# An expert loop in laps of 24 tiles, route weights on GpSimd, and a summation with four slots

**Profiler page.** One profiled execution on the slowest core, in us unless ns is written; L12 is line 12 of the kernel. 1 busy time (PEld: TensorE's weight loads), 2 busy tenths in 40 slices (PEclk: granted clock), 3 DMA queues, 4 the chain that ended last, 5 costly groups with the idle time before them and its releaser, 6 DMA issues.

```text
span 1358.7 us, 20839 instructions
## 1 busy us (share of the span) xinstructions
PE 845.5 (62%) x5172; PEld 534.5 (39%) x5188; DVE 706.7 (52%) x1636; ACT 466.7 (34%) x1004; POOL 389.4 (29%) x394
## 2 busy tenths in 40 slices
PE   2448888887872299985777773213877878870000
PEld 1124555444531133322655562112666767750000
DVE  5366666665624244424566545798443444436343
ACT  2315666565631034432242320000555555540000
POOL 7500000000034111110111110001655555537775
PEclk7759999999996699995999987555888998885555
DMA  3655544445245747741221210000555555673443
GB/s 107 198 69 58 59 53 51 50 49 55 30 145 200 174 110 157 163 117 45 69 64 54 85 32 31 0 0 12 151 156 156 158 166 146 147 132 112 139 136 112
DMA packets 150597, 134.06 MB, mean 99 GB/s; under 512 B 58016, under 2 KB 136384, under 8 KB 150048
## 3 DMA queue, kind: packets, MB, share of 16 engines
q1 hardware_dynamic: 136784, 99.97, 32.4%
q0 software_dynamic: 12240, 33.44, 10.8%
q10 hardware_dynamic: 1536, 0.20, 0.1%
HBM read 92.95 MB, written 40.00 MB: 98 GB/s over the span
## 4 chain that ended last, share of the span: by engine, by line
PE 35%; issue 29%; DVE 13%; DMA 9%; POOL 6%; SPq 4%; ACT 2%; DVEq 1%; POOLq 0%; ACTq 0%
PE ps L1091 6%; PE ps L1103 5%; PE ps L866 4%; DMA step_region<-y_rows,step_region 3%; PE ps L1097 3%; DMA weights_region<-in_x 3%; DVE step_region L1672 3%; PE ps L996 2%; POOL step_region L1840 1%; DVE step_region L1631 1%; DVE step_region L1630 1%; PE ps L835 1%; PE ps L857 1%; PE ps L837 1%; SPq L475 1%
## 5 line engine op out<-in xcount | busy, mean ns | idle before, releaser
L1819 POOL DMA_INDIRECT step_region<-x_d,step_region x159 | 151.4, 952 | 235.0 <-DVE step_region L1642 180.6
L1347 DVE TENSOR_REDUCE weights_region<-ps 128x2 f32<-128x512 f32 x256 | 162.9, 683 | 57.6 <-PE ps L700 57.1
L1652 DVE COPY step_region<-ps 128x256 f32<-128x256 f32 x159 | 67.5, 425 | 156.4 <-PE ps L1097 153.6
L1091 PE MATMUL ps<-step_region 128*128 128x128 f32 x636 | 114.3, 308 | 52.7 <-issue 49.5
L1150 ACT ACTIVATE weights_region<-ps 128x1024 f32<-128x1024 f32 x128 | 129.0, 1023 | 38.0 <-PE ps L740 36.7
L1091 PEld LDWEIGHTS ps<-step_region 128*128 128x128 f32 x636 | 102.7, 216 | 81.8 <-issue 64.9
L700 PE MATMUL ps<-weights_region 96*128 96x256 bf16 x512 | 93.3, 293 | 63.8 <-DMA weights_region<-in_x 48.9
L1103 PE MATMUL ps<-weights_region,step_region 128*128 x318 | 109.7, 430 | 0.2 <-DVE step_region L1659 0.2
L1840 POOL DMA_INDIRECT step_region<-y_rows,step_region x96 | 96.5, 1005 | 41.7 <-issue 25.3
L1292 ACT ACTIVATE step_region<-weights_region 128x256 f32 x159 | 65.2, 410 | 122.0 <-DVE step_region L1624 74.9
L1747 POOL TENSOR_TENSOR weights_region<-weights_region 8x256 bf16<-8x256 f32 x32 | 20.0, 626 | 286.2 <-ACT weights_region L1136 286.2
(11 more groups left out here) (215 smaller groups left out, 1512.3 us busy)
## 6 DMA issues: line engine op xcount, KB each, us to landing
y_rows<-step_region SPq DMA_DIRECT2D x159, 128.0 KB
weights_region<-in_w SPq DMA_DIRECT2D x4, 2048.0 KB, 8.1
weights_region<-in_w SPq DMA_DIRECT2D x16, 512.0 KB, 4.0
step_region<-x_d SPq DMA_DIRECT2D x16, 256.0 KB, 3.5
step_region<-in_cond SPq DMA_DIRECT2D x16, 256.0 KB, 4.1
q_parts<-weights_region SPq DMA_DIRECT2D x24, 128.0 KB, 2.5
k_parts<-weights_region SPq DMA_DIRECT2D x24, 128.0 KB, 2.3
weights_region<-q_parts SPq DMA_DIRECT2D x16, 192.0 KB
```

The costliest lines, as they stand in the source:

```text
L1091: mm = pe.matmul(ps[:, HIDDEN + r % 2, 0:128], w1_now[:, r % 2, c * 128:(c + 1) * 128], x_turned[:, r % 2, c, :], start=c == 0, stop=c == ...
L1347: dve.tensor_reduce(neg_max[:, r % RING, :, h], ps[:, h % 2, :].rearrange("p (c t) -> p c t", c=KC), AX.X, ALU.max, negate=True).then_inc( ...
L1819: pool.indirect_dma_start(x_rows[:, r % AHEAD, :], None, x2_d, bass.IndirectOffsetOnAxis(ap=tile_token[:, r % AHEAD:r % AHEAD + 1], axis=0 ...
```

**Old kernel.**

| | before |
|---|---|
| time, median of 3 runs | 1367.6 us (1365.34, 1367.6, 1372.39) |
| the profiled execution, span from first to last instruction | 1358.7 us |
| PE (TensorE) busy | 845.5 us, 62% |
| DVE (VectorE) busy | 706.7 us, 52% |
| ACT (ScalarE) busy | 466.7 us, 34% |
| POOL (GpSimd) busy | 389.4 us, 29% |
| mean granted TensorE clock | 0.814 |

**Task.**

```python
# x2d: 2048 tokens x 256; 64 experts, 6 for each token
shared = relu2(x2d @ w_up_shared) @ w_down_shared
scores = sigmoid(x2d @ gate_w.T)
_, eidx = lax.top_k(masked, TOP_K)          # masked: scores + gate_bias, in the 4 best of 8 groups
w = jnp.take_along_axis(scores, eidx, axis=1)
w = w / (w.sum(axis=-1, keepdims=True) + 1e-20) * ROUTED_SCALE
route_w = zeros.at[arange(T)[:, None], eidx].set(w)
h = jnp.einsum('th,ehi->tei', x2d, w1_experts)      # 64 x 256 x 128
a = relu2(h) * route_w[:, :, None]
routed = jnp.einsum('tei,eih->th', a, w2_experts)   # 64 x 128 x 256
x = x + shared + routed
```

**Patch.** The expert loop runs in laps of 24 tiles, six in all; TensorE and ScalarE load 24 expert numbers at the head of a lap, and those of the tiles before and behind the laps with one load each. GpSimd picks the scores of the chosen experts by a product with the one-hot mask and six halving additions, while VectorE builds the token table; VectorE then normalizes them in five small operations, ahead of the first token index. SyncE loads all base rows (2 MB) in one transfer behind those operations, and the sums are formed in that buffer, one place for each image. The summation is written out for the 16 images instead of looped, with four slots for the gathered rows; the row numbers are taken where they lie, without a copy by VectorE.

```diff
--- before.py
+++ after.py
@@ -53,9 +53,13 @@
 OUT_RING = 3
 TILES = (B * C * TOP + E * 127) // 128
 FIRST_TILE = 4
-TILE_LAPS = (TILES - 2 - FIRST_TILE) // AHEAD
+LAP = 4 * AHEAD
+TILE_LAPS = (TILES - 2 - AHEAD - FIRST_TILE) // LAP
 LIST = TILES + 3 + AHEAD
 MOST = B * C // 128
+SUM_RING = 4
+FOLDS = 6
+WEIGHED = (FOLDS + 1) * (B // 4)
 
 
 def program(nc, x, cond, cwq, cwk, cwv, cb, awq, awkv, abq, abkv, ident, ident16, causal,
@@ -241,6 +245,7 @@
         slot_i = step_region.carve([C, B, TOP], I32)
         lane_i, tile_i = step_region.carve([C, B, TOP], I32), step_region.carve([C, B, TOP], I32)
         lane_f, tile_f = step_region.carve([C, B * TOP]), step_region.carve([C, B * TOP])
+        picked_w = step_region.carve([C, 4, TOP, E])
         assert step_region.taken <= AT_R
         step_region.taken = scratch
         picked = step_region.carve([C, 4, TOP, E])
@@ -259,11 +264,10 @@
         w1_now = step_region.carve([128, 2, T])
         tile_token = step_region.carve([128, AHEAD], U32)
 
-        base_e = step_region.carve([128, 2, T])
-        sum_e = step_region.carve([128, 2, T])
-        token_row = step_region.carve([128, 2, TOP], U32)
-        step_region.taken = one_hot_end
-        parts_e = step_region.carve([128, 2, TOP, T])
+        assert step_region.taken <= SUM_RING * TOP * T
+        step_region.taken = 0
+        parts_e = step_region.carve([128, SUM_RING, TOP, T])
+        sum_e = step_region.carve([128, B, T])
         assert step_region.taken <= AT_R
         w1_all = weights_region.all[:, 0:E * T].rearrange("p (e t) -> p e t", e=E)
         w2_all = weights_region.all[:, E * T:2 * E * T].rearrange("p (e t) -> p e t", e=E)
@@ -332,10 +336,9 @@
         d_out = [sem(f"d_out{k}") for k in range(OUT_RING)]
         go = sem("go")
 
-        e_idx, e_sum = sem("e_idx"), sem("e_sum")
-        e_rows = [sem(f"e_rows{k}") for k in range(2)]
-        e_base = [sem(f"e_base{k}") for k in range(2)]
-        e_out = [sem(f"e_out{k}") for k in range(2)]
+        weighed = sem("weighed")
+        e_sum, e_base, e_out = sem("e_sum"), sem("e_base"), sem("e_out")
+        e_rows = [sem(f"e_rows{k}") for k in range(SUM_RING)]
 
         block = ctx.enter_context(nc.Block())
 
@@ -388,31 +391,32 @@
             for t in range(-2, FIRST_TILE):
                 step(t, t)
             with engine.Fori(0, TILE_LAPS) as i:
-                for k in range(FIRST_TILE, FIRST_TILE + AHEAD):
-                    step(i * AHEAD + k, k)
-            for t in range(FIRST_TILE + TILE_LAPS * AHEAD, TILES + 1):
+                for k in range(FIRST_TILE, FIRST_TILE + LAP):
+                    step(i * LAP + k, k)
+            for t in range(FIRST_TILE + TILE_LAPS * LAP, TILES + 1):
                 step(t, t)
 
 
 
         def expert_steps(engine, step, shift):
-            registers = [engine.alloc_register(f"expert{k}") for k in range(AHEAD)]
+            registers = [engine.alloc_register(f"expert{k}") for k in range(LAP)]
 
             def experts(t, n):
                 engine.reg_load(registers[0:n], tile_expert[0:1, bass.ds(t, n)])
                 return [engine.snap(r, min_val=0, max_val=E - 1) for r in registers[0:n]]
 
-            def alone(t):
-                step(t, t, experts(t + shift, 1)[0] if tile_there(t + shift) else None)
-
-            for t in range(-2, FIRST_TILE):
-                alone(t)
+            def span(first, end):
+                at = max(first + shift, 0)
+                known = experts(at, min(end + shift, TILES) - at)
+                for t in range(first, end):
+                    step(t, t, known[t + shift - at] if tile_there(t + shift) else None)
+
+            span(-2, FIRST_TILE)
             with engine.Fori(0, TILE_LAPS) as i:
-                known = experts(i * AHEAD + FIRST_TILE + shift, AHEAD)
-                for k in range(FIRST_TILE, FIRST_TILE + AHEAD):
-                    step(i * AHEAD + k, k, known[k - FIRST_TILE])
-            for t in range(FIRST_TILE + TILE_LAPS * AHEAD, TILES + 1):
-                alone(t)
+                known = experts(i * LAP + FIRST_TILE + shift, LAP)
+                for k in range(LAP):
+                    step(i * LAP + FIRST_TILE + k, FIRST_TILE + k, known[k])
+            span(FIRST_TILE + TILE_LAPS * LAP, TILES + 1)
 
         def tile_there(t):
             return not isinstance(t, int) or 0 <= t < TILES
@@ -634,6 +638,10 @@
             sp.wait_ge(c_base_out, 16 * PAIRS)
 
 
+            sp.wait_ge(routed_to, 5)
+            sp.wait_ge(weighed, WEIGHED + 5)
+            sp.dma_start(sum_e[:, :, :], base_d.rearrange("b c t -> c b t")).then_inc(e_base, 16)
+
             def store_rows(t, r):
                 sp.wait_ge(d_ysb, t + 1)
                 sp.dma_start(y_rows[bass.ds(t * 128, 128), :], y_sb[:, r % OUT_RING, :]).then_inc(d_out[r % OUT_RING], 16)
@@ -645,28 +653,10 @@
             tile_steps(sp, step)
 
 
-            def load_base(b, k):
-                sp.dma_start(base_e[:, k, :], base_d[bass.ds(b, 1), :, :].rearrange("a c t -> (a c) t")).then_inc(e_base[k], 16)
-
-            sp.wait_ge(d_y, TILES)
-            for k in range(2):
-                load_base(k, k)
-
-            def step(b, k, first):
+            for b in range(B):
                 sp.wait_ge(e_sum, (b + 1) * TOP)
-                sp.dma_start(out[bass.ds(b, 1), :, :].rearrange("a c t -> (a c) t"), sum_e[:, k, :]).then_inc(e_out[k], 16)
-                if not (isinstance(b, int) and b + 2 >= B):
-                    load_base(b + 2, k)
-
-            for k in range(2):
-                step(k, k, True)
-            with sp.Fori(1, B // 2 - 1) as i:
-                for k in range(2):
-                    step(i * 2 + k, k, False)
-            for k in range(2):
-                step(B - 2 + k, k, False)
-            for k in range(2):
-                sp.wait_ge(e_out[k], 16 * B // 2)
+                sp.dma_start(out[b:b + 1, :, :].rearrange("a c t -> (a c) t"), sum_e[:, b, :]).then_inc(e_out, 16)
+            sp.wait_ge(e_out, 16 * B)
 
 
         @block.tensor
@@ -1638,6 +1628,18 @@
             dve.wait_ge(routed_to, 5)
 
 
+            dve.wait_ge(weighed, WEIGHED)
+            dve.tensor_reduce(total[:, :], raw[:, :, :], AX.X, ALU.add).then_inc(weighed, 1)
+            dve.wait_ge(weighed, WEIGHED + 1)
+            dve.tensor_scalar(total[:, :], total[:, :], 1e-20, None, ALU.add).then_inc(weighed, 1)
+            dve.wait_ge(weighed, WEIGHED + 2)
+            dve.reciprocal(total_inv[:, :], total[:, :]).then_inc(weighed, 1)
+            dve.wait_ge(weighed, WEIGHED + 3)
+            dve.tensor_tensor(raw[:, :, :], raw[:, :, :], total_inv[:, :].unsqueeze(2).broadcast_to([C, B, TOP]), ALU.mult).then_inc(weighed, 1)
+            dve.wait_ge(weighed, WEIGHED + 4)
+            dve.tensor_scalar(weight[:, :, :], raw[:, :, :], ROUTED_SCALE, None, ALU.mult).then_inc(weighed, 1)
+            dve.wait_ge(weighed, WEIGHED + 5)
+
             def index(t, r):
                 dve.tensor_copy(tile_token[:, r % AHEAD:r % AHEAD + 1], row_token[:, bass.ds(t, 1)]).then_inc(d_idx, 1)
 
@@ -1661,57 +1663,15 @@
             tile_steps(dve, step)
 
 
-            def step(b, k, first):
-                dve.wait_ge(e_rows[k], ((b - k) // 2 + 1) * 16 * TOP)
-                dve.wait_ge(e_base[k], ((b - k) // 2 + 1) * 16)
-                if not first:
-                    dve.wait_ge(e_out[k], (b - k) // 2 * 16)
+            dve.wait_ge(e_base, 16)
+            for b in range(B):
+                k = b % SUM_RING
+                dve.wait_ge(e_rows[k], (b // SUM_RING + 1) * 16 * TOP)
                 for j in range(TOP):
                     if j:
                         dve.wait_ge(e_sum, b * TOP + j)
-                    dve.scalar_tensor_tensor(sum_e[:, k, :], parts_e[:, k, j, :], weight[:, bass.ds(b, 1), j:j + 1].rearrange("p a j -> p (a j)"),
-                                             sum_e[:, k, :] if j else base_e[:, k, :], ALU.mult, ALU.add).then_inc(e_sum, 1)
-
-
-            def row_index(b, k):
-                dve.tensor_copy(token_row[:, k, :], row_of[:, bass.ds(b, 1), :].rearrange("p a j -> p (a j)")).then_inc(e_idx, 1)
-
-            dve.wait_ge(d_y, TILES)
-            for k in range(2):
-                row_index(k, k)
-
-            done += 3
-            for n in range(B // QB):
-                bs = slice(n * QB, (n + 1) * QB)
-                dve.tensor_tensor(picked[:, :, :, :], one_hot[:, bs, :, :],
-                                  scores[:, bs, :].unsqueeze(2).broadcast_to([C, QB, TOP, E]), ALU.mult).then_inc(routed, 1)
-                dve.wait_ge(routed, done + 1 + 2 * n)
-                dve.tensor_reduce(raw[:, bs, :], picked[:, :, :, :], AX.X, ALU.add).then_inc(routed, 1)
-                dve.wait_ge(routed, done + 2 + 2 * n)
-            done += 2 * (B // QB)
-            dve.tensor_reduce(total[:, :], raw[:, :, :], AX.X, ALU.add).then_inc(routed, 1)
-            dve.wait_ge(routed, done + 1)
```

(50 more changed lines are left out.)

**Estimate beforehand.** TensorE was taken to set the expert loop's pace, with GpSimd's gathers as its floor and as the summation's bound. 1367.6 - 45 (laps) - 5 (last tiles) - 5 (summation) + 9.5 (added costs) = 1322 us, range 1302 to 1343.

**Outcome.** The edit cost 0.92% of the run time.

The changed kernel takes 1377.1 us (median of 6 runs, 1375.3 to 1382.0) beside 1366.7 us of the kernel before in the same comparison: ratio 1.0092, 95% interval 1.0056 to 1.0127. The profiled execution spans 1373.3 us against 1358.7.

A forecast was written before the change was run, and what follows sets the result against it.

The forecast's parts named there:

- The stop at a lap's turn: Expert loop: PE starts 1.99 us late at each turn; laps of 24 remove three turns of four, perhaps 2 us more for registers.
- strongest counter-case: Turn grows to 8 us, loop saves about 10 us only, GpSimd costs the token table 15 us: about 1370 us.
- The time of the tiles between two turns: Expert loop: tiles 1.2 us apart inside a lap; 24 tiles take 32 to 34 us instead of 40.
- GpSimd's floor: Expert loop: gathers of 0.95 us with 0.30 between them allow no less than 30 us for 24 tiles.
- What the long lap could have given: Expert loop: six laps of 24 save 36 to 48 us, taken as 45.
- The clock: Expert loop: clock halves briefly behind the turn in two laps of three; a long lap has one slow restart of 1.4 us.
- The last tiles: Last 20 tiles, 38 us, stretched by one-by-one register loads and stores of y_rows; one load gives back perhaps 5 us.
- The weights: GpSimd's weights, some 30 us, fit beside the 59 us of the token table and may slow VectorE: +3 us.
- Five small operations ahead of the first index: VectorE's five small operations ahead of the first gather add 1.5 us.
- The 2 MB of base rows ahead of the first gathers: Base rows loaded in front of the first gathers and stores add 5 us.
- The summation: Bound by GpSimd's 96 gathers, 125 us; without VectorE's weight computation beside it and lap turns, about 5 us go.

**Why the prediction was wrong.**

The prediction gave 1322 us (1302 to 1343): 50 us saved in the expert loop, 5 in the summation, 9.5 lost elsewhere. Measured were 1377 us, a loss of 10 to 13.

**The main cause of the outcome is GpSimd's computation of the route weights beside VectorE's routing work: it makes the stage of the token table 10.5 us longer (88.1 to 98.6 us), and the expert loop, which should have paid for it many times over, gave 0.4 us (272.5 to 272.1).** Another 4.9 us lie between the table and the first tile, most of it the transfer of the base rows, which the change moved there. With the weights moved alone, the kernel took 1375.1 us beside 1366.7; with the long laps alone 1365.9 beside the same 1366.7; with everything but the long laps 1378.0 beside 1364.4.

**The stop at a lap's turn: the step that failed most.** The prediction took the 2 us that TensorE stops at the turn of a lap of six as a cost of the turn, with perhaps 2 us more for more registers, and removed three turns of four. It is a cost of the registers. Six loaded at once stop TensorE for 1.4 to 2.1 us, twelve for about 3.1, twenty-four for 6.6 to 7.1: (6.75 - 1.85) / 18 = 0.27 us each. There are 159 tiles and 159 numbers to load however they are grouped, so lengthening the lap moved the stops together and removed none: TensorE's waits for nothing that the trace shows, at the first matmuls of its tiles, add up to 49.5 us before and 50.3 us after. With the numbers replaced by constants, in the same long laps, the stop was gone and the kernel took 1330.4 us; so reading the numbers, not the jump, is the price. The Trainium skill, page "Runtime: NRT & Kernel Launch", section "Instruction fetch mechanics", puts a register load at about 200 ns for each register even in bulk. The trace agrees that bulk saves nothing, though the figure differs: 0.27 us here, from on-chip memory, where that page speaks of loads from HBM. The prediction had a turn of 8 us in its strongest counter-case and gave it little weight. The last six tiles of the kernel before were the place to see it: with one number loaded for each, its weight loads waited only 0.2 to 0.6 us, and tiles came 1.2 us apart. The prediction read the last 20 tiles the other way round, as stretched by single loads, which only six of them have.

**The time of the tiles between two turns.** The prediction gave GpSimd's floor rightly: 0.95 us for a gather and 0.30 between two, 1.25 us a tile, 30 us for 24. It put a tile between two turns at 1.2 us in the long lap as in the short one, with one slow restart of 1.4 us for each lap, 1.26 us in all, and so drew no consequence from the floor; measured were (195.7 - 5 x 6.8) / 120 = 1.35 us. Before, TensorE ran a tile in about 1.2 us at full clock, and GpSimd used TensorE's stops of 2 us to catch up, as six gathered tiles are buffered. A stop of 6.8 us outlasts the buffers: GpSimd waits 7.4 us at the turn and then has 30 us of gathers ahead of it whatever TensorE does, 38 to 40 us a lap. With the same numbers loaded in four groups of six inside the long lap, GpSimd's longest wait fell from 7.9 to 2.4 us, 120 tiles took 182.8 us instead of 195.7, and the kernel 1357.3 us beside 1366.7. That run has other things in it too: TensorE ran at 1.2 GHz for 9 us against 22, and ScalarE waits 11.7 us in all for earlier stores to land against 25.6. It shows that the long stop costs beyond its length; how much of the 13 us is the gathers and how much the clock, the runs don't part.

**What the long lap could have given.** Short stops alone don't gain this. With everything of the change but in laps of six, TensorE also stopped for six numbers at a time, GpSimd's longest wait was 2.7 us, and the same 120 tiles took 200.3 us; the kernel took 1378.0 us. So fewer turns do save something, about 20 us in the expert tiles (275.7 to 254.8) where the prediction had 45, as long as no turn loads more numbers. Of the 17.6 us in these 120 tiles the stops, 1.66 us on average instead of 1.93, are about 5; the next paragraph has the rest.

**The clock.** The prediction counted on fewer slow restarts. It read a slow restart behind two turns of three; over 120 tiles it was 11 of 20. Each time TensorE, back at work after a stop of 1.8 to 2.1 us, fell to 1.2 GHz and was back at 2.4 about 3.4 us later, and six such tiles took 10.6 us on average instead of 9.1: 37 us at 1.2 GHz in all. After, the clock has fallen while TensorE still stands in the long stop, and it then works at 1.2 GHz for 3.2 to 6.1 us. The mean granted clock of those tiles is 0.91 before and 0.89 after, but the second figure counts 20 us in which TensorE stood still; at work it ran slow for 22 us. So this step came out in its direction; with the gathers close to setting the pace, it gave little. With the loads in sixes in the long lap only 3 of 20 stops, 9 us in all, were followed by the slow clock, against 12 of 20, 40 us, in laps of six with the same other parts. At 1.5 us each, nine fewer are an estimated 13 of the 17.6 us between the two. Why the clock fell behind turns and not behind stops of nearly the same length inside the lap stays open.

**The last tiles.** The prediction took 5 us from the last 20 tiles through fewer loads. The last 36 take 62.1 us before, 62.2 after, and 62.5 with the loads in sixes. They have a limit of their own, 1.73 us a tile, with the DMA engines busy 74% to 77% of the time where the earlier tiles need 56% to 60% for more bytes. Register loads aren't that limit: with no number loaded at all they took 65.2 us, in which ScalarE waited 25.3 us for earlier stores to land. Nothing was run to say why these transfers cost more.

**The weights: cause seen, size missed.** The prediction had GpSimd's work at 30 us, rightly beside the table (it measured 35), and allowed 3 us for slowing VectorE. It was 10.5: this term was named and mis-sized. Many of VectorE's operations that start under a running operation of GpSimd end when that one ends: a cast of 96 elements took 2.98 us instead of 0.21, and a comparison of 0.30 us took 2.79. Begun 25 us later, beside the one-hot masks, the same work of GpSimd lengthened the table stage by 24.1 us, the masks of 0.35 us now averaging 0.60, and left the earlier operations alone; the kernel took 1388.7 us. The Trainium skill, page "SBUF — State Buffer", section "SBUF: two separate sides", calls the port pair that the two engines share "an exclusive lock, not a bandwidth split": whichever starts first holds it for the whole instruction, against VectorE's two-port modes or two inputs in SBUF. The trace agrees: products with two inputs in SBUF, casts and scalar operations were held until GpSimd's end, the reductions kept their 1.753 us, and GpSimd waits too, its six halving additions taking 7.4 us where VectorE's products start among them and 4.7 to 4.8 where none does.

**The smaller terms.** Five small operations ahead of the first index: 1.5 us predicted, 1.3 measured. The 2 MB of base rows ahead of the first gathers: 5 predicted, 3.6 to 3.8 measured, as the difference between kernels with and without it; from the first gather to the first transposition it is 6.6 us instead of 3.0. The summation: bound by GpSimd's 96 gathers as predicted, 3.1 us gained where 5 were forecast; with the weights alone moved it gained 3.9, so all of that gain is the end of VectorE's weights beside the gathers, and the four slots, the unrolling and the resident base rows gave nothing that shows.

**What to carry to other kernels.**

Before an idle time at a loop's turn is divided by the number of turns, look at what is done there once for each item: find a second place with another count (a single load, a load of twelve) and see whether the stop scales. Where several engines are close to each other's pace, keep unavoidable stops shorter than the buffers between them, and take the loop's length and the size of a load as two separate choices: in this kernel a lap of 24 tiles with four loads of six took about 20 us less than the same lap with one load of 24, and about as much less than laps of six with one load each. Work moved to GpSimd beside VectorE isn't free because GpSimd is idle: its operations are time in which the neighbour's casts, scalar operations and two-input products can stand still. The same 35 us cost VectorE 10.5 us in one place and 24.1 us in another.

**What the runs showed of the hardware that was not expected.**

Loading a register from on-chip memory stopped TensorE for about 0.27 us each, and ScalarE for nearly as long (6.2 us for 24), whether 6, 12 or 24 were asked for in one instruction. A loop body of 24 tiles with constant operands turned without a stop that the trace shows; with six loads at the turn, the stop there was about 0.25 us longer than the same load inside the lap (1.7 to 1.9 against 1.4 to 1.7 us as a rule), and over 120 tiles TensorE's clock fell to 1.2 GHz behind three of five such turns and behind none of the 15 stops inside a lap. GpSimd's product of 1,536 elements took 3.1 us in the changed kernel and 3.5 us on average among VectorE's masks, so it waits for VectorE as well.
